# Tables of sine and exponential loaded by one-column operations in other stages, and an unread product at two places of attention step one

## The diff under test

ScalarE takes the exponential of one column into an unused column at the key of the second result of the second half (`w2`, 1, 1), and the sine of it behind the last query projection (`pv`, 1). Each has its table loaded there. The first turn has no second feed-forward, and so no `w2`. TensorE makes one product of 128 x 512 with the identity at each of the two places of `av` in step one of the first unit, into bank 7, which nobody reads; the first product of `av` that is read clears the bank.

```diff
@@ sequence_order
-            if last[0] >= 0:
-                o.append(("av", *last, 0))
+            o.append(("av", *last, 0) if last[0] >= 0 else ("idle", "av", 1))
             o.append(("s", u, c, 2))
             piece()
             o.append(("s", u, c, 3))
-            if last[0] >= 0:
-                o.append(("av", *last, 1))
-                if c == 0:
-                    o.append(("ot", u - 1))
+            o.append(("av", *last, 1) if last[0] >= 0 else ("idle", "av", 1))
+            if c == 0 and u:
+                o.append(("ot", u - 1))
             piece()
@@ ScalarE
                         a(q_parts[:, 0, m, h * HALF:(h + 1) * HALF], src, ACT.Identity, bias=bq[:, m:m + 1]).then_inc(S["part1"], 1)
+                    elif key in (("pv", 1), ("w2", 1, 1)):
+
+                        a(cols[:, 60:61], minus_half, ACT.Sin if k == "pv" else ACT.Exp)
@@ TensorE
                     elif k == "idle":
 
+                        if key[1] == "av":
+                            take(pe, b, ("ot", 0))
                         for _ in range(key[2]):
-                            mm(bank[3], ident[:], w_f2[:, 0:2, :].rearrange("p a n -> p (a n)"), start=True, stop=True)
+                            mm(bank[7 if key[1] == "av" else 3], ident[:], w_f2[:, 0:2, :].rearrange("p a n -> p (a n)"), start=True, stop=True)
```

## The program it belongs to

```python
x = _layernorm(x + _L0_attn_ref(x, ...))   # linear attention with decay, elu+1 features, sigmoid gate
x = _layernorm(x + _L0_ffn_ref(x, ...))    # sigmoid(xr W_r) * (relu(xk W_k)^2 W_v)
x = _layernorm(x + _L1_attn_ref(x, ...))
x = _layernorm(x + _L1_ffn_ref(x, ...))

# _L1_attn_ref: 16 query heads in 4 groups, 16 wide; attention over the 1024 positions of a sequence (queries in two halves, so 8 units)
scores = jnp.einsum('bghnd,bhsd->bghns', q, k)
attn = jax.nn.softmax(scores / SCALE, axis=-1)
out = jnp.einsum('bghns,bhsd->bghnd', attn, v)
...
# _L1_ffn_ref
hidden = jnp.einsum('bsd,df->bsf', x, W1) + b1
imag = w_imag * jnp.sin(theta + hidden * 0.1)
quantum_phase = jnp.cos(theta) * w_real + jnp.sin(theta) * w_imag
act = jax.nn.relu(hidden + quantum_phase * imag * 0.1)
return jnp.einsum('bsf,fd->bsd', act, W2) + b2
```

## Where the time went without the edit

| what | before |
| --- | --- |
| time, median of 3 runs (lowest to highest) | 6991.78 us (6985.73 to 6992.32) |
| the profiled execution: time, span | 6994.8 us, 6993.1 us |
| busy share of the span: PE, DVE, ACT, POOL | 93%, 70%, 53%, 17% |
| mean granted TensorE clock | 0.983 |
| loads of the Exp table ahead of the softmax attention (L859) | 16, one for each sequence, at 269.53 us to 6741.64 us |
| from that load to the next load of the Sigmoid table, by turn (from 700.32 us on) | 208.4, 205.4, 208.4, 205.1, 206.5, 205.5, 205.3, 205.2, 208.3, 205.7, 205.2, 208.5, 205.3, 206.4 us |
| starts of three pairs of exponentials in the first unit, at a granted clock of 1.00 | 3309.42, 3311.55, 3314.03 us |

### Its profile

How to read it: one execution, slowest core, us unless ns; L and a number is a source line. 1 busy time by engine, 2 the same in 40 slices (tenths; PEclk the granted TensorE clock), 3 DMA queues, 4 the chain that set the end, 5 groups by cost and what they waited for, 6 DMA issues and landing times.

```text
span 6993.1 us, 119693 instructions
## 1 busy us (share of the span) xinstructions
PE 6472.8 (93%) x35616; PEld 3555.5 (51%) x35616; DVE 4884.8 (70%) x9803; ACT 3678.2 (53%) x4903; POOL 1219.2 (17%) x1826
## 2 busy tenths in 40 slices
PE   6899999999999999999999999999999999999998
PEld 5355373553736536364363644636446374553734
DVE  4867668576685766857678586785867758677585
ACT  3453735537455474544646446464464645647455
POOL 1013021130211203012030120302203022130212
PEclk9899999999999999999999999999999999999999
DMA  1302011020110201102011020110301103011020
GB/s 46 50 8 43 17 31 30 8 46 18 31 26 8 46 18 31 26 8 51 13 31 26 8 51 13 31 26 8 56 8 31 26 8 56 8 31 29 16 44 7
DMA packets 144384, 187.36 MB, mean 27 GB/s; under 512 B 32736, under 2 KB 76768, under 8 KB 143712
## 3 DMA queue, kind: packets, MB, share of 16 engines
q1 hardware_dynamic: 143712, 179.00, 13.8%
HBM read 124.38 MB, written 50.33 MB: 25 GB/s over the span
## 4 chain that ended last, share of the span: by engine, by line
PE 55%; issue 21%; DVE 12%; POOL 7%; ACT 2%; DVEq 1%; SPq 1%; DMA 0%; POOLq 0%; ACTq 0%
PE banks L1179 15%; PE bank L1393 10%; PE bank L1361 9%; DVE neg L1090 5%; PE banks L1381 5%; PE banks L1425 4%; PE bank L1179 3%; PE bank L1292 3%; DVE neg L1082 2%; POOL r L739 2%; PE banks L1190 2%; PE bank L1290 1%; ACT r L859 1%; POOL ln_s L722 1%; PE bank L1190 1%
## 5 line engine op out<-in xcount | busy, mean ns | idle before, releaser
L859 ACT ACTIVATE r<-banks 128x1024 f32<-128x1024 f32 x2048 | 2002.4, 1024 | 560.4 <-PE banks L1381 558.6
L1090 DVE TENSOR_REDUCE neg<-bank 128x1 f32<-128x512 f32 x2560 | 1646.7, 685 | 471.6 <-PE bank L1361 468.1
L1393 PE MATMUL bank<-r,v_aug 128*32 128x512 f32 x8192 | 1108.3, 615 | 10.1 <-ACT r L859 10.1
L1082 DVE TENSOR_REDUCE neg<-bank 128x1 f32<-128x1024 f32 x768 | 919.4, 1219 | 147.9 <-PE bank L1361 141.0
L720 POOL TENSOR_TENSOR ln_s<-ln_s,cols 128x1 f32<-128x1 f32 x512 | 131.1, 256 | 3821.5 <-DVE ln_s L956 3821.5
L1425 PE MATMUL banks<-w_f,r 128*128 128x256 f32 x2048 | 566.3, 403 | 24.2 <-DVE r L1137 16.0
L1412 PE MATMUL banks<-r_a,w_f 128*128 128x512 f32 x1024 | 539.4, 636 | 33.7 <-DVE r L1137 33.3
L1425 PEld LDWEIGHTS banks<-w_f,r 128*128 128x128 f32 x2048 | 351.4, 189 | 180.1 <-issue 99.8
L739 POOL TENSOR_TENSOR r<-r 128x512 f32<-128x512 f32 x256 | 326.1, 1274 | 517.7 <-DVE r L1128 517.1
L714 POOL TENSOR_TENSOR r<-r 128x256 f32<-128x256 f32 x256 | 198.0, 773 | 1131.3 <-DVE r L1027 1131.3
L814 ACT ACTIVATE r<-banks 128x512 f32<-128x512 f32 x128 | 76.1, 595 | 502.3 <-PE banks L1190 502.3
(11 more groups left out here) (171 smaller groups left out, 11502.9 us busy)
## 6 DMA issues: line engine op xcount, KB each, us to landing
q_scratch<-q_parts SPq DMA_DIRECT2D x64, 512.0 KB, 4.3
q_first<-q_scratch SPq DMA_DIRECT2D x192, 128.0 KB, 4.5
q_second<-q_scratch SPq DMA_DIRECT2D x192, 128.0 KB, 6.1
q_own<-q_scratch SPq DMA_DIRECT2D x192, 128.0 KB, 7.8
q_late<-q_scratch SPq DMA_DIRECT2D x192, 128.0 KB, 6.3
xs<-x SPq DMA_DIRECT2D x64, 256.0 KB, 2.8
out<-xf SPq DMA_DIRECT2D x32, 512.0 KB, 3.0
w_f<-W SPq DMA_DIRECT2D x2, 1024.0 KB, 9.2
```

The source lines that it names most:

```text
L859: a(probs[:, 4 * (c % 2) + h, :], ps03[:, lo:lo + 2, :].rearrange("p a n -> p (a n)"), ACT.Exp, scale=1.0 / HD ** 0.5).then_inc(S["p"], 1)
L1082: last = v.tensor_reduce(neg[:, u % 2, n:n + 1], ps47[:, lo:lo + 2, :].rearrange("p a n -> p (a n)"), AX.X, ALU.max, negate=True).then_inc ...
L1090: v.tensor_reduce(neg2[:, n, r:r + 1], src, AX.X, ALU.max, negate=True).then_inc(S["mx"], 1)
L1393: last = mm(bank[7][32 * h:32 * h + 32, :], v_aug[:, TT * r + c, u % KV, :], probs[:, 4 * (c % 2) + h, r * HALF:(r + 1) * HALF], start=(c ...
```

## A guess before measuring

In attention step one the next exponential sets the pace and waits for TensorE. Savings of 28 us in 15 turns and 14 us from longer low stretches, together about 43 us, gave 6949 us, range 6922 to 6984.

## Measured

New time over old: 0.9978, so close to no change.

| what | before | with the change |
| --- | --- | --- |
| median time (lowest to highest) of 10 runs | 6991.68 us (6982.23 to 6998.05) | 6976.07 us (6967.81 to 6981.01) |
| ratio of the times, 95% interval | | 0.9978 (0.9968 to 0.9987) |
| span of the profiled execution | 6993.1 us | 6977.0 us |
| mean granted TensorE clock | 0.983 | 0.990 |

The change makes the kernel 15.6 us faster: by 0.22%, with an interval of 0.13 to 0.32%, and by about a third of the 43 us that were forecast.

The account below looks back on a forecast made before the run.

Parts of the forecast that it names:

- The Exp load is off the path, and the load of the sine was never on it.: Attention step one: the 1.28 us Exp load leaves the path, 15 times; moving the Sine load saves nothing.
- Each product costs 0.593 us and delays the third scores by 0.55 us.: Attention step one: two added products of 0.593 us a turn; the first holds the third scores back by about 0.55 us.
- The clock stays at 2.4 GHz in step one and that gives 1.7 to 2.1 us in a turn with the shorter fall (6.8 us).: Attention step one: clock stays at 2.4 GHz, gaining 1.7 to 2.1 us a turn, 28 us in 15 turns.
- The four turns with the longer fall (10.2 us) lose 3.1 us more and get that back as well.: Attention step one: four turns with the long low stretch took 3.1 us more, two 1.1 us more; all regained, 14 us.
- Behind step one a turn costs nothing more.: Rest of the turn after attention step one: the prediction's sum has no term for any added cost there.

## Afterwards

### Why the forecast was right in step one and wrong in the sum

**The main cause of the outcome.** The two unread products of attention step one keep TensorE's granted clock at 2.4 GHz there, where it had been at 1.2 GHz for 6.8 or 10.2 us in each turn. The start of attention (from ScalarE's third copy of row maxima to its first output copy) went from 25.84 to 23.60 us in the mean of the 14 whole turns, 31 us in all. Half of that was given back at the end of the turn, where TensorE stands still for about 2 us at its loop's jump: the clock now falls to 1.2 GHz behind this stand for 3.41 us in 12 of 14 turns, where before it fell in 4. The end of the turn went from 37.84 to 38.92 us, 15 us in all. The mean turn got 1.36 us shorter and the kernel 15.6 us faster.

Neither half of the change is needed for a gain of this size, and the gains of the halves don't add. With the two one-column operations alone the kernel took 0.9978 of the time before, as with the whole change (0.9978), and with the two products alone 0.9968.

Point by point:

- *The Exp load is off the path, and the load of the sine was never on it.* The second half is right: the first sine that is read stood 138.46 us behind the turn's first Sigmoid load before and 138.50 us after, as it waits for GpSimd. The first half is right in kind and small: with the products in place, the Exp load at its old place made the start of attention 23.93 instead of 23.60 us, 0.33 us a turn of the 1.28 us that the load takes. The one-column operations also cost something. The turn up to the third copy of maxima took 224.2 us in undisturbed turns without them and 224.3 to 224.4 us with them. The kernel with the products alone took 6970.09 us (ratio 0.9968), so no run shows a gain from the operations when the products are there.
- *Each product costs 0.593 us and delays the third scores by 0.55 us.* Mis-sized: the row that the price was read from counts two entries for each product, of 0.593 us each. A product took 1.02 to 1.13 us at the full clock, and the third exponential waited 0.91 us. It did no harm: the seventh exponential came 7.97 us behind the copy of maxima, against 9.41 us before.
- *The clock stays at 2.4 GHz in step one and that gives 1.7 to 2.1 us in a turn with the shorter fall (6.8 us).* Right: 25.3 us became 23.6 us. That it was the products, and not the earlier exponentials, is shown by the two halves: with the operations alone the clock fell in all 14 turns (25.23 us), with the products alone in none (23.93 us). The last sequence is the exception: there the clock fell for 10.24 us in spite of the products, and the start of attention took 27.79 us against 25.30 us before.
- *The four turns with the longer fall (10.2 us) lose 3.1 us more and get that back as well.* Half right. Of the 3.1 us in those four turns 1.4 us was lost in step one, and went. The other 1.7 us was lost at the turn's end, by the fall behind the stand, which I had put down to step one; it did not go.
- *Behind step one a turn costs nothing more.* This is the step that failed: the sum has no term for it, and counts on about 7 us there that would go (1.7 us in four turns). Instead the falls behind the stand went from 4 to 12 of 14 turns and cost 15 us. That is 22 of the 27 us by which the forecast of 6949 us was too fast. The last sequence is 4 more: 1.9 us to be won there by the forecast, and 2.5 us lost.

That the turn's end pays is read from its length in each turn: 37.2 to 38.2 us without the fall and 38.9 to 39.3 us with it in the changed kernel and in the kernel before. That the fall does not need the new instructions is shown by three kernels: the kernel before has it in 4 of 14 turns, the kernel with the one-column operations alone in 1, and the kernel with the products alone has it in 7 turns and not in the other 7 (38.88 against 37.28 us for two of them).

Two things about the stand go with the fall. One is its length. With the products alone the stands with a fall behind them lasted 1.94 to 2.29 us, and six of the seven others 1.79 to 1.91 us. In the changed kernel the twelve with a fall lasted 2.15 to 2.54 us. The other is its place in time. In the kernel before, four stands of 2.07 to 2.39 us had no fall behind them, and these began 172.8 to 173.4 us behind the fall in step one, while those with a fall began 174.9 to 175.2 us behind it. In the changed kernel the falls at the turn's end begin at 2598.37, 3028.45, 3458.53 and 3888.61 us, each 430.08 us behind the last, while the turns last 429.8 to 430.1 us, so that the stand hardly moves against them from one turn to the next. A turn without a fall, about 428.1 us by the sum of its parts, would move it by more. This fits twelve falls in 14 turns, but it is an argument from the trace, and no run shows it by itself.

The Trainium skill, "TensorE: Matmul & The Clock Gate", section "What's actually happening", says that the watch behind the clock is free-running and does not begin anew with a kernel. The runs agree as far as they go: the falls keep their distance of 430.08 us where the turns differ in length, and the same kernel took 6967.81 to 6981.01 us in ten runs.

Making the turn longer did not cost its full price. With three more unread products before the next turn, 2.05 us of work more in each turn, the falls at the turn's end went from 12 of 14 to 1, and the kernel lost by the ratios 12.6 us, give or take 9 us, instead of 31 us. The added products also made the stand shorter (1.47 to 1.59 us in ten of 14 turns; the one turn with a fall had 1.98 us), and this alone may have kept the clock up.

The stand itself belongs to the jump of TensorE's loop: with the turns written out there is none ahead of the next turn's first transposes. The gain was lost elsewhere: TensorE then waited 1.91 us for VectorE, the rest of attention took 1.1 us a turn longer, falls of 10.2 us came up in step one in 12 of 14 turns, and the time was 0.9996 of that before. The Trainium skill, "Runtime: NRT & Kernel Launch", section "Instruction fetch mechanics", says that a taken branch to a place that isn't held makes the engine fetch its instructions before it goes on. The 1.78 to 2.54 us at the jump in the four kernels without added products, and their absence without one, agree. With added products ahead of the jump a part of the stand, or all of it, came some instructions behind it (1.56 us ahead of the eighth transpose in one turn with three more).

**What stays open.** Why the clock falls behind one stand and not behind another was read from the traces, not set in a run: no experiment changed the place of the stand and nothing else, or its length and nothing else. Why the stand is longer in some turns than in others isn't known either. The fastest kernel, with the products alone, still has the fall at the end of half of its turns, and none was tried that is rid of it without more work. Why the products hold the clock in step one of the 14 turns and not in the last sequence, nor with TensorE's turns written out, is open too.

### What to carry to other kernels

A short wait of TensorE costs twice where the granted clock falls behind it: look up the clock in windows around each wait, in several turns, and not only in the mean. An unread product in such a wait can hold the clock (here 1.9 us a turn for two products alone), but price the whole turn with it: after a change in one stretch the clock may fall behind another stand, and the gain shrinks by what that fall costs (1.8 us here). Before a run is read as a shift in time, check that the stands themselves are still the same: here added products cut one of about 2.2 us into two or made it 1.5 us. Moving a table load out of the path is worth only what the path wins by it, 0.33 us of 1.28 us here.

### What the runs showed of the hardware

- Low stretches of the clock lasted 3.41, 6.83 or 10.24 us. One of 3.41 us at the turn's end cost 1.5 to 2.0 us, one of 10.24 us in step one 4.2 us.
- At the turn's end the shortest stand of TensorE with a fall of the clock behind it lasted 1.94 us, and stands of up to 2.48 us had none.
- A product of 128 x 512 with 32-bit values is two entries in the trace, 0.593 us each and 1.02 us together at the full clock.
- The jump of TensorE's loop left it standing for 1.78 to 2.54 us. Taking the jump out gained 0.3 us at the turn's end, since VectorE was waited for right behind it.
- With TensorE's turns written out, executions of one kernel took 6978.82 to 7023.49 us, and the mean granted clock went from 0.991 in the fastest to 0.985 in the slowest.
